# Two decoder normalisations applied on ScalarE instead of VectorE, and the work of all engines put into another order

**Profile.** The page is one execution under the profiler, slowest core; times in us unless marked ns, Lnnn a source line. Parts: engine busy times, 40 slices in busy tenths (PEclk is TensorE's granted clock), DMA queues, the critical chain, the costliest instruction groups (busy, mean ns, idle before and its releaser), DMA issues.

```text
span 4603.6 us, 127406 instructions
## 1 busy us (share of the span) xinstructions
PE 4428.3 (96%) x46160; PEld 3276.2 (71%) x46160; DVE 3798.0 (82%) x6516; ACT 2691.8 (58%) x5570; POOL 910.7 (20%) x1295
## 2 busy tenths in 40 slices
PE   4899999999999999999999999999999999999997
PEld 3677777777777777777777777777777777777775
DVE  4788888888888888888888888888888888888884
ACT  2565666566566556656656656665665665565562
POOL 1112212112122122122122122121121221221220
PEclk7999999999999999999999999999999999999998
DMA  5222222222222222222222222222222222222220
GB/s 178 72 83 71 74 79 75 75 76 79 75 72 80 75 72 79 78 70 77 83 68 77 83 70 75 82 71 74 79 76 75 76 79 73 72 81 76 72 67 22
DMA packets 248557, 353.22 MB, mean 77 GB/s; under 512 B 49952, under 2 KB 116288, under 8 KB 247872
## 3 DMA queue, kind: packets, MB, share of 16 engines
q1 hardware_dynamic: 234832, 340.44, 24.8%
q10 hardware_dynamic: 13680, 12.16, 0.9%
HBM read 331.97 MB, written 16.89 MB: 76 GB/s over the span
## 4 chain that ended last, share of the span: by engine, by line
PE 77%; DVE 14%; ACT 4%; issue 3%; DMA 0%; ACTq 0%; SPq 0%; DVEq 0%; POOL 0%; POOLq 0%
PE GP L654 23%; PE GP L646 15%; PE GP L761 11%; PE SC L716 11%; PE GP L774 6%; PE GP L786 5%; DVE PR L1033 3%; PE SC L697 3%; DVE NM_xa L1015 3%; DVE XN_D L996 2%; PE SC L684 2%; ACT QT_ca L882 2%; PE GP L639 1%; DVE OB L1046 1%; DVE st6D L981 1%
## 5 line engine op out<-in xcount | busy, mean ns | idle before, releaser
L861 ACT ACTIVATE PR<-PR 128x1024 f32<-128x1024 f32 (+2 forms) x768 | 802.8, 1058 | 270.6 <-DVE PR L1026 252.2
L654 PE MATMUL GP<-ff_sb,HID 128*128 128x256 f32 (+1 forms) x3072 | 712.5, 385 | 1.5 <-ACT HID L901 0.9
L654 PEld LDWEIGHTS GP<-ff_sb,HID 128*128 128x128 f32 (+1 forms) x3072 | 562.9, 188 | 113.6 <-issue 36.0
L901 ACT ACTIVATE HID<-GP,col_sb 128x256 f32<-128x256 f32 (+1 forms) x1024 | 357.2, 420 | 455.8 <-PE GP L786 455.8
L786 PE MATMUL GP<-YTF,ff_sb 128*128 128x256 f32 x2048 | 482.5, 384 | 2.0 <-ACT YTF L842 1.1
L1015 DVE TENSOR_REDUCE NM_sa<-SC 128x4 bf16<-128x1024 f32 (+1 forms) x384 | 447.5, 1204 | 22.5 <-PE SC L697 22.5
L786 PEld LDWEIGHTS GP<-YTF,ff_sb 128*128 128x128 f32 x2048 | 385.7, 191 | 65.2 <-issue 12.1
L1026 DVE TENSOR_TENSOR PR<-SC,tk_ca 120x1024 f32<-120x1024 f32 x256 | 306.8, 1220 | 78.2 <-PE SC L716 78.2
L1046 DVE STREAM_TRANSPOSE OB<-GP 128x512 f32<-128x512 f32 x448 | 317.5, 709 | 41.4 <-PE GP L761 41.3
L1026 DVE TENSOR_TENSOR PR<-SC,tk_sa 128x1024 f32<-128x1024 f32 x256 | 301.4, 1219 | 50.0 <-PE SC L716 50.0
L1015 DVE TENSOR_REDUCE NM_ca<-SC 128x8 bf16<-128x960 f32 x256 | 282.0, 1141 | 42.3 <-PE SC L697 42.3
(11 more groups left out here) (181 smaller groups left out, 8804.4 us busy)
## 6 DMA issues: line engine op xcount, KB each, us to landing
w_ring<-in_wm SPq DMA_DIRECT2D x1024, 256.0 KB, 2.7
XT<-in_x_t SPq DMA_DIRECT2D x64, 256.0 KB, 2.8
X<-in_x SPq DMA_DIRECT2D x64, 256.0 KB, 2.7
out<-YF SPq DMA_DIRECT2D x64, 256.0 KB, 2.2
CT<-in_ctxt_t SPq DMA_DIRECT2D x64, 120.0 KB, 2.1
C<-in_ctxt SPq DMA_DIRECT2D x64, 120.0 KB, 2.5
QT_xa<-MT_xa SPq DMA_DIRECT2D x256, 4.0 KB
ff_sb<-in_wff ACTq DMA_DIRECT2D x4, 1024.0 KB, 7.1
```

Source lines behind the costliest of these rows:

```text
L654: i = mm(b_[0:nt, D * t:D * (t + 1)], src[:, k, nt * t:nt * (t + 1)], w[:, k, :], start=k == 0, stop=k == n_k - 1)
L861: nc.scalar.activation(dst, src, ACT.Exp).then_inc(p_ready["sem"][ACT_LAG[s]], 1)
L901: i = nc.scalar.activation(HID[a][:, mi, :], b_[:, n * m:n * (m + 1)], ACT.Relu, bias=col("enc_ff1" if a == "A" else "dec_ff1", mi), scale ...
```

**Old kernel.**

- median of three launches: 4604.52 us (4604.2 to 4606.71)
- the profiled execution, its own time: 4605.44 us
- its span in the trace: 4603.6 us
- PE busy: 4428.3 us, 96%
- DVE busy: 3798.0 us, 82%
- ACT busy: 2691.8 us, 58%
- POOL busy: 910.7 us, 20%
- chain that ended last: PE 77%, DVE 14%, ACT 4%, issue 3%
- mean granted clock of TensorE: 0.989 of full

**Reference program.**

```python
def _L0_xattn_ref(query, key_value, ...):        # query 64x256x256, key_value 64x120x256
    ...
    attn = jax.nn.softmax(scores, axis=-1)
    ...
    x = query + out
    return (x - mu) / jnp.sqrt(var + EPS) * ln_gamma + ln_beta

def _L1_xattn_ref(src, tgt, ...):                # src = context, tgt = result of the layer above
    def _ln(x, s, b):
        m = jnp.mean(x, axis=-1, keepdims=True)
        v = jnp.mean((x - m) ** 2, axis=-1, keepdims=True)
        return (x - m) * jax.lax.rsqrt(v + EPS) * s + b
    ...
    x = src
    x = x + _mha(_ln(x, enc_n1_s, enc_n1_b), _ln(x, enc_n1_s, enc_n1_b), enc_in_w, enc_in_b, enc_out_w, enc_out_b, eb)
    h = _ln(x, enc_n2_s, enc_n2_b)
    memory = x + (jax.nn.relu(h @ enc_ff1_w.T + enc_ff1_b) @ enc_ff2_w.T + enc_ff2_b)
    ...
    y = tgt
    yn = _ln(y, dec_n1_s, dec_n1_b)                                  # the first decoder norm, D1
    y = y + _mha(yn, yn, dec_sa_in_w, dec_sa_in_b, dec_sa_out_w, dec_sa_out_b, sb)
    y = y + _mha(_ln(y, dec_n2_s, dec_n2_b), memory, ...)            # the second, D2
    h = _ln(y, dec_n3_s, dec_n3_b)                                   # the third, D3
    return y + (jax.nn.relu(h @ dec_ff1_w.T + dec_ff1_b) @ dec_ff2_w.T + dec_ff2_b)
```

**Change tried.** The `nx` steps of D1 and D3 go from DVE's list to ACT's. DVE computed (x - mean) * rstd with two tensor_scalar instructions per norm; ACT computes x * rstd + shift with two activations of the same 128x256 tiles, where shift = -mean * rstd comes from POOL in two more instructions of one element a partition, behind the inverse deviation. ACT signals them through semaphores of its own (`xn_by_act`), and the steps that waited for these norms wait on those. The orders of all five lists are new, and nearly every lag is one or two higher because each list begins at another point of the item. At set-up, the loads that stood ahead of the fifth matrix stand ahead of the fourth.

```diff
--- before.py
+++ after.py
@@ -88,36 +88,36 @@
 
 
 PE_ORDER = """
-    v.SA/2 st.SA.1/2 pv.CA.0/3 k.ENC/1 v.ENC/1 st.SA.0/2 q.ENC/1 k.XA/0 o.CA.0/3 o.CA.1/3 mb.ENC.0/1 mx.ENC.0/1
-    q.XA/0 pv.SA.0/2 st.SA.2/2 mt.ENC/1 f2.A/2 pv.SA.1/2 st.ENC.0/1 yt.ff/3 o.SA.0/2 o.SA.1/2 f1.B.3/3 f1.B.0/3
-    mem/2 mx.XA.0/0 f1.B.2/3 yt.CA/2 k.CA/2 mx.XA.1/0 q.CA/2 f1.B.1/3 mb.CA.0/2 mx.CA.0/2 mt.XA/0 v.XA/0
-    pv.ENC.0/1 yt.SA/1 mb.CA.1/2 mx.CA.1/2 q.SA/1 o.ENC/1 st.XA.0/0 k.SA/1 mt.CA/2 st.XA.1/0 f2.B.1/3 mb.SA.2/1
-    mx.SA.2/1 pv.XA.0/0 pv.XA.1/0 v.CA/2 mb.SA.1/1 mx.SA.1/1 f2.B.0/3 et.ff/1 mb.SA.0/1 mx.SA.0/1 o.XA.0/0
-    f1.A.0/1 st.CA.1/2 o.XA.1/0 mt.SA/1 f1.A.1/1 et.ENC/0 st.CA.0/2 pv.CA.1/2
+    mb.SA.0/3 mx.SA.0/3 f1.A.0/3 o.XA.1/2 st.CA.0/4 mt.SA/3 f1.A.1/3 et.ENC/2 pv.CA.1/4 q.XA/1 st.SA.1/3
+    pv.CA.0/4 q.ENC/2 k.ENC/2 st.SA.0/3 v.SA/3 o.CA.0/4 o.CA.1/4 mb.ENC.0/2 mx.ENC.0/2 k.XA/1 pv.SA.0/3
+    st.SA.2/3 mt.ENC/2 f2.A/3 yt.ff/4 pv.SA.1/3 st.ENC.0/2 mem/3 o.SA.0/3 o.SA.1/3 f1.B.0/4 k.CA/3 f1.B.1/4
+    yt.CA/3 mx.XA.1/1 v.ENC/2 q.CA/3 mx.XA.0/1 yt.SA/2 f1.B.2/4 mb.CA.0/3 mx.CA.0/3 mt.XA/1 k.SA/2 v.XA/1
+    mb.CA.1/3 mx.CA.1/3 q.SA/2 pv.ENC.0/2 st.XA.0/1 mt.CA/3 f1.B.3/4 st.XA.1/1 pv.XA.0/1 o.ENC/2 mb.SA.2/2
+    mx.SA.2/2 f2.B.0/4 st.CA.1/3 pv.XA.1/1 o.XA.0/1 v.CA/3 mb.SA.1/2 mx.SA.1/2 et.ff/2 f2.B.1/4
 """
 ACT_ORDER = """
-    st.CA.0.0/3 st.CA.0.1/3 v.SA/2 f1.A.1/2 st.SA.1.0/2 k.ENC/1 st.SA.1.1/2 q.ENC/1 v.ENC/1 qr.ENC/1 k.XA/0
-    st.SA.0.0/2 st.SA.0.1/2 q.XA/0 qr.XA/0 mt.ENC/1 st.SA.2.1/2 st.SA.2.0/2 yt.ff/3 f1.B.0/3 mem/2 f1.B.3/3
-    st.ENC.0.1/1 yt.CA/2 f1.B.2/3 k.CA/2 q.CA/2 qr.CA/2 st.ENC.0.0/1 f1.B.1/3 mt.XA/0 yt.SA/1 v.XA/0 q.SA/1
-    st.XA.0.1/0 st.XA.0.0/0 k.SA/1 st.XA.1.1/0 st.XA.1.0/0 mt.CA/2 qr.SA/1 v.CA/2 et.ff/1 f1.A.0/1 st.CA.1.1/2
-    mt.SA/1 st.CA.1.0/2 et.ENC/0
+    f1.A.0/3 mt.SA/3 f1.A.1/3 st.CA.0.1/4 st.CA.0.0/4 et.ENC/2 q.XA/1 st.SA.1.1/3 st.SA.1.0/3 q.ENC/2 k.ENC/2
+    qr.ENC/2 v.SA/3 st.SA.0.1/3 st.SA.0.0/3 k.XA/1 qr.XA/1 mt.ENC/2 nx.D3/4 st.SA.2.1/3 st.SA.2.0/3 mem/3
+    yt.ff/4 st.ENC.0.1/2 f1.B.0/4 k.CA/3 yt.CA/3 f1.B.1/4 nx.D1/2 q.CA/3 v.ENC/2 qr.CA/3 yt.SA/2 f1.B.2/4
+    mt.XA/1 k.SA/2 v.XA/1 st.ENC.0.0/2 q.SA/2 qr.SA/2 st.XA.0.1/1 st.XA.0.0/1 mt.CA/3 f1.B.3/4 st.XA.1.1/1
+    st.XA.1.0/1 v.CA/3 st.CA.1.0/3 et.ff/2 st.CA.1.1/3
 """
 DVE_ORDER = """
-    st.CA.0.1/3 pv.CA.1/3 st.SA.1.0/2 st.SA.1.1/2 pv.CA.0/3 st.SA.0.0/2 st.SA.0.1/2 kr.ENC/1 o.CA/3 kr.XA/0
-    mx.ENC.0.0/1 mx.ENC.0.1/1 ln.D3/3 st.SA.2.1/2 st.SA.2.0/2 nx.D3/3 pv.SA.0/2 pv.SA.1/2 f2.A/2 st.ENC.0.1/1
-    o.SA/2 ln.D2/2 st.ENC.0.0/1 nx.L0/1 nx.D2/2 mx.XA.0.1/0 mx.XA.0.0/0 ln.D1/1 mx.XA.1.1/0 mx.XA.1.0/0 kr.CA/2
-    nx.D1/1 mx.CA.0.0/2 mx.CA.0.1/2 pv.ENC.0/1 mx.CA.1.1/2 mx.CA.1.0/2 o.ENC/1 ln.E2/1 nx.E2/1 kr.SA/1 ln.E1/0
-    f2.B.1/3 mx.SA.2.0/1 mx.SA.2.1/1 pv.XA.0/0 mx.SA.1.0/1 mx.SA.1.1/1 pv.XA.1/0 mx.SA.0.1/1 mx.SA.0.0/1
-    f2.B.0/3 nx.E1/0 st.CA.1.1/2 o.XA/0 st.CA.1.0/2 ln.L0/0 st.CA.0.0/2
+    f2.B.1/5 mx.SA.0.0/3 mx.SA.0.1/3 ln.E1/2 o.XA/2 ln.L0/2 nx.E1/2 st.CA.0.1/4 nx.L0/2 st.CA.0.0/4 pv.CA.1/4
+    st.SA.1.1/3 st.SA.1.0/3 pv.CA.0/4 st.SA.0.0/3 st.SA.0.1/3 kr.ENC/2 o.CA/4 mx.ENC.0.1/2 mx.ENC.0.0/2 ln.D3/4
+    st.SA.2.1/3 st.SA.2.0/3 pv.SA.0/3 kr.XA/1 f2.A/3 pv.SA.1/3 st.ENC.0.1/2 o.SA/3 ln.D2/3 st.ENC.0.0/2 nx.D2/3
+    ln.D1/2 mx.XA.1.0/1 mx.XA.1.1/1 kr.CA/3 mx.XA.0.0/1 mx.XA.0.1/1 mx.CA.0.1/3 mx.CA.0.0/3 mx.CA.1.0/3
+    mx.CA.1.1/3 kr.SA/2 pv.ENC.0/2 pv.XA.0/1 mx.SA.2.1/2 o.ENC/2 mx.SA.2.0/2 f2.B.0/4 ln.E2/2 st.CA.1.1/3
+    st.CA.1.0/3 nx.E2/2 pv.XA.1/1 mx.SA.1.0/2 mx.SA.1.1/2
 """
 POOL_ORDER = """
-    ln.D3/3 add.dec_ff2/3 add.ca_bo/2 ln.D2/2 affine/1 ln.D1/1 add.sa_bo/1 add.xa_bo/0 ln.E2/1 add.enc_ff2/1
-    ln.E1/0 add.enc_bo/0 ln.L0/0
+    ln.E1/2 ln.L0/2 ln.D3/4 affine/2 add.dec_ff2/4 ln.D2/3 add.ca_bo/3 add.enc_bo/2 ln.D1/2 add.sa_bo/2
+    add.xa_bo/1 ln.E2/2 add.enc_ff2/2
 """
 SP_ORDER = """
-    ldCT/0 ldXT/0 w.k.XA/0 w.o.CA/3 w.q.XA/0 w.o.SA/2 w.k.CA/2 w.q.CA/2 w.v.XA/0 mv.ENC/1 w.q.SA/1 w.o.ENC/1
-    w.k.SA/1 w.v.CA/2 mv.XA/0 ldX/0 w.o.XA/0 w.v.SA/1 w.k.ENC/0 ldC/0 mv.CA/2 w.v.ENC/0 store/3 w.q.ENC/0
-    mv.SA/1
+    store/5 w.k.ENC/2 ldXT/1 ldCT/1 mv.SA/3 w.o.CA/4 w.k.XA/1 w.o.SA/3 w.k.CA/3 w.v.ENC/2 w.q.CA/3 mv.ENC/2
+    w.k.SA/2 w.v.XA/1 w.q.SA/2 w.o.ENC/2 mv.XA/1 w.o.XA/1 ldX/1 w.v.CA/3 w.q.XA/0 mv.CA/3 w.q.ENC/1 w.v.SA/2
+    ldC/1
 """
 
 
@@ -259,7 +259,7 @@
     ordered(PE, PE_LAG, o_steps(a)[-1], ("yt", a), 1)
 ordered(PE, PE_LAG, o_steps(ENC)[-1], ("et", "ff"))
 exclusive((F1A, F2A), (F1B, F2B))
-for l in ("E1", "E2", "L0", "D1", "D2", "D3"):
+for l in ("E1", "E2", "L0", "D2"):
     ordered(DVE, DVE_LAG, ("nx", l), ("ln", l), 1)
 ordered(POOL, POOL_LAG, ("add", "dec_ff2"), ("add", "ca_bo"), 1)
 ordered(POOL, POOL_LAG, ("add", "ca_bo"), ("add", "sa_bo"), 1)
@@ -328,6 +328,7 @@
         mv = {l: sb("mv" + l, [P, TQ, 2]) for l in LNS}
         ve = {l: sb("ve" + l, [P, TQ]) for l in LNS}
         rstd = {l: sb("rstd" + l, [P, TQ]) for l in LNS}
+        shift = {l: sb("shift" + l, [P, TQ]) for l in ("D1", "D3")}
 
         PS_GP = ps("GP", [P, N_GP, 512])
         PS_SC = ps("SC", [P, N_PAIR, 2, 512])
@@ -344,10 +345,10 @@
                 at[x] = lag, n[lag]
             return {"sem": {lag: sem(f"{name}{lag}") for lag in n}, "n": n, "at": at}
 
-        def tiled(name, steps, tiles):
+        def tiled(name, steps, tiles, lags=DVE_LAG):
 
             labels = [(s[1], t) for s in steps for t in range(tiles[s[1]])]
-            return signal(name, {(s[1], t): DVE_LAG[s] for s in steps for t in range(tiles[s[1]])}, labels)
+            return signal(name, {(s[1], t): lags[s] for s in steps for t in range(tiles[s[1]])}, labels)
 
         def of(order, *kinds):
             return [s for s in order if s[0] in kinds]
@@ -369,6 +370,8 @@
         stats = tiled("stats", of(DVE, "ln"), ln_tiles)
         aggr = tiled("aggr", of(DVE, "ln"), ln_tiles)
         xn_ready = tiled("xn_ready", of(DVE, "nx"), ln_tiles)
+        xn_by_act = tiled("xn_by_act", of(ACTE, "nx"), ln_tiles, ACT_LAG)
+        shift_ready = tiled("shift_ready", [s for s in POOL if s in (("ln", "D1"), ("ln", "D3"))], ln_tiles, POOL_LAG)
         eps_added = signal("eps_added", POOL_LAG, of(POOL, "ln"))
         rstd_ready = signal("rstd_ready", POOL_LAG, of(POOL, "ln"))
         pre_added = signal("pre_added", POOL_LAG, of(POOL, "add"))
@@ -546,7 +549,7 @@
                     load_first("ldCT", CT, ctxt_t)
                 elif n == 2:
                     load_first("ldC", C, ctxt)
-                elif n == 4:
+                elif n == 3:
                     load_first("ldX", X, x)
                     for a in range(4):
                         sp.dma_start(wo[:, a].rearrange("p c n -> p (c n)"), wm[:, 4 * a + 3]).then_inc(wo_loaded, 16)
@@ -578,7 +581,7 @@
                         continue
                     if kind == "mv":
                         a = s[1]
-                        while n_loaded_once[0] <= 4:
+                        while n_loaded_once[0] <= 3:
                             ahead_of_matrix(n_loaded_once[0])
                             n_loaded_once[0] += 1
                         wait(sp, (act_done, ("mt", a), seq))
@@ -602,7 +605,7 @@
...
-                        wait(sp, (xn_ready, ("D1", TQ - 1), before(seq)), (pre_added, ("add", "sa_bo"), before(seq)))
+                        wait(sp, (xn_by_act, ("D1", TQ - 1), before(seq)), (pre_added, ("add", "sa_bo"), before(seq)))
...
@@ -728,7 +731,7 @@
                         wait(pe, (xn_ready, ("E1" if a == ENC else "E2", 0), seq), free)
                         i = transposes(b_, XE["E1" if a == ENC else "E2"], LK, 1)
                     elif kind == "yt":
-                        wait(pe, (xn_ready, ({SA: "D1", CA: "D2", "ff": "D3"}[a], TQ - 1), seq), free)
+                        wait(pe, (xn_ready if a == CA else xn_by_act, ({SA: "D1", CA: "D2", "ff": "D3"}[a], TQ - 1), seq), free)
                         i = transposes(b_, YF if a == "ff" else XN["D1" if a == SA else "D2"], P, TQ)
                     elif kind == "q":
                         wait(pe, (loaded["ldXT"], ("ldXT",), seq) if a == XA else
@@ -865,6 +868,14 @@
                         wait(act, (act_done, ("q", a), seq))
                         copy(QR[a][:, :, 0:w], QT[a][:, 0, :, 0:w]).then_inc(qr_ready["sem"][ACT_LAG[s]], 1)
                         continue
+                    if kind == "nx":
+                        src, dst = (X, XN["D1"]) if a == "D1" else (Y[CA], YF)
+                        wait(act, (shift_ready, (a, TQ - 1), seq),
+                             (full, ("yt", SA), before(seq)) if a == "D1" else (loaded["store"], ("store",), before(seq)))
+                        for t in range(TQ):
+                            nc.scalar.activation(dst[:, t, :], src[:, t, :], ACT.Identity, bias=shift[a][:, t:t + 1],
+                                                 scale=rstd[a][:, t:t + 1]).then_inc(xn_by_act["sem"][ACT_LAG[s]], 1)
```

(18 more changed lines are left out.)

**Forecast.** TensorE was taken to bound the kernel, busy 678.85 of 690 us in the middle. Shorter waits less new ones, 34 + 6 - 4 = 36 us less, gave 4568 us, with a range of 4538 to 4600 us.

**Effect.** Change in run time: +2.0%.

The changed kernel took 4694.65 us (median of four launches, 4693.3 to 4699.2), against 4604.74 us for the kernel before in launches beside it: slower by a ratio of 1.0195 (95% interval 1.0183 to 1.0207), 90 us. A gain of 36 us had been forecast. The span of the profiled execution is 4691.5 us against 4603.6. The mean granted clock is 0.988 against 0.989, and 1.00 in the middle of both spans, so the clock does not explain the loss.

A forecast was written before the change was run, and what follows sets the result against it.

The forecast's parts named there:

- The 36 us that the new order was to win: Whole kernel: 34 us from the first two waits plus 6 from the third, less 4 of new waits.
- The old waits: Three TensorE waits of every item, 65 us: transposed D1 33.3, cross-attention's bf16 queries 16.0, first attention's row maxima 15.9.
- TensorE bounds the kernel, and what an order can win is its idle time: Middle of the span: TensorE idle 11.15 of 690 us, 72 us over roughly 4460, about 1.1 us an item.
- The two waits for ScalarE: TensorE's waits for transposed D1 and cross-attention's bf16 queries: more steps in between shrink them from 49 to about 15 us.
- the third: TensorE's wait for the first attention's row maxima: less VectorE work shrinks it from 16 to 10 us.
- New waits come to 4 us: New TensorE waits, above all because D1 passes through GpSimd and a ScalarE that also evicts projections: 4 us.
- VectorE is relieved by 1.6 us an item: Norms D1 and D3: four instructions, 2 x 408 and 2 x 400 ns, leave VectorE; ScalarE gets four about as long.
- The detour through GpSimd and ScalarE as the way to a slower time: D1's path: 1.5 us wait in each of 64 items, old waits shrink only 0.6; about 4662 us; slower 0.12.
- Start, end and set-up unchanged: Start and end, 50 and 74 us, keep their length; moved set-up loads change nothing that TensorE waits for.

**Why the prediction was wrong.**

**The main cause.** The change made the kernel slower, 4604.74 to 4694.65 us, because in two places the new lists let TensorE arrive before the result that it needs. The first is the second decoder norm, D2. From the addition that makes its input to its end VectorE needs 5.17 us for it, as before (5.18), since its two normalising instructions run beside a large GpSimd instruction in both kernels; but the new TensorE list had shortened TensorE's other work in that stretch from 5.70 to 4.23 us, and TensorE waited about 1 us in each of 64 items. With GpSimd's two additions there moved behind the next inverse deviation VectorE needs 3.92 us, and 53 us came back. The second is the third decoder norm, D3. Its normalisation stands in ScalarE's in-order list ahead of two exponentials, where it waits for GpSimd's shift (minus mean times inverse deviation), 94.0 us in 64 items; put behind them (with TensorE's transposes of its result three steps later) it gave back 44 us. Both moves together gave back 96 us, to 4598.23 us, which is the whole loss and a little more. The 36 us that the new order was to win did not appear even then: from the first item to the last that kernel takes 4384.3 us, the kernel before 4383.8. The old waits are gone, but TensorE waits 42.2 us for the PSUM banks that the first attention's row maxima hold, 28 us of it only since the two additions were moved, and 16.7 us for exponentials.

**TensorE bounds the kernel, and what an order can win is its idle time.** Right, and it was also what could be lost: in a stretch of 690 us the idle time went from 11.15 to 22.3 us. (The time between filling and draining, put at 4460 us, is 4480 by the stretches that it names; the 72 us of idle time stay.) Idle time is not all of it: over the whole span TensorE is busy 16.3 us longer with the same instructions, 4428.3 to 4444.6 us, of which the prediction had nothing and whose cause is open. With GpSimd's two additions moved it is busy 4427.4 us.

**The two waits for ScalarE, for the transposed D1 and for the bf16 queries of the decoder's cross-attention, fall from 49 to about 15 us, and the third, for VectorE's row maxima, from 16 to 10.** The direction was right, the first size too small and the second too large. The first two went altogether, from 33.3 and 16.0 us to nothing in the list. The one behind the first attention's row maxima went from 15.9 to 13.6 us. The count of the steps was right but for a name: the second step put between those queries and their scores is the transposes of D1, not the small transpose of the maxima.

**New waits come to 4 us.** This is the step that failed. They came to 128 us: 66.7 for VectorE's normalised D2, 44.5 and 16.5 for ScalarE's exponentials. Less the 52 us by which the old ones fell, that is 76 us more of waits where the sum had 36 us less. The prediction named only the path of the moved D1 as a place for new waits. That path was never short: TensorE waited 0.7 us in all for the D1 that ScalarE normalised, and once, at the start, 5.4 us for its D3. The waits arose in places of which the prediction says nothing. For D2 it would have taken one look at the steps between the self-attention's output and D2's transposes: a feed-forward step, the memory's transposes and one of the score steps had left that stretch and a key projection had come in, while VectorE's 5.18 us in the timeline before, of TensorE's 5.70, left only half a microsecond to spare. For D3 it would have taken a look at the neighbours of the new ScalarE step.

**VectorE is relieved by 1.6 us an item, and ScalarE takes about as much.** VectorE's four instructions went, 93 us of busy time over the span, and it was still 95 us busier. ScalarE's four took 593 ns each and not some 400, 140 us in all; it had the room in sum (busy 2801.3 us of 4691.5), but not at the place of D3. VectorE's part is the second half of the same mistake: a VectorE instruction was priced as if it took the same time wherever it stood. The scaling of the products with the values takes 427 ns in the mean before and 622 after, which is 88 us over 448 instructions; the masked keys of two attentions add 67 us (49.7 to 84.1 and 37.8 to 70.5) and D2's normalisation 20 us. In the timeline each stretched instruction runs beside a GpSimd addition. With only GpSimd's list changed and the same VectorE list, D2's two instructions went from 1032 to 417 ns each and the cross-attention's keys from 696 to 915. With GpSimd's multiplication by gamma and addition of beta moved as well, one of the scalings went from 1.17 to 0.43 us, and another, now beside it, from 0.42 to 0.92. So the length follows what GpSimd runs beside the instruction. A reduction is not stretched: in the kernel before, two row maxima took 2.21 us together, 1.1 us each as in the mean of all (1142 ns), beside a GpSimd addition that began with them:

```profile
2035.06 2.21 DVE L1015 TENSOR_REDUCE NM_xa<-SC 128x8 bf16<-128x960 f32 x2
2035.07 1.28 POOL L1107 TENSOR_TENSOR X<-X,row_sb 128x512 f32<-128x512 f32 x1
```

The Trainium skill, "SBUF — State Buffer", section "Who interferes with whom", gives a rule for it: VectorE and GpSimd share a pair of SBUF ports. A tensor_scalar can enter a two-port mode, and then one of the two engines has the pair for a whole instruction while the other waits; a VectorE instruction with two SBUF inputs contends with GpSimd's reads; and a tensor_reduce never contends on this chip. The traces agree: the keys and the normalisation are tensor_scalar instructions, up to 915 and 1032 ns in the mean, the scaling has two SBUF inputs, and the reduction kept its 1.1 us. In which mode the tensor_scalar instructions ran no trace shows.

**The detour through GpSimd and ScalarE as the way to a slower time.** The prediction named it, a wait of 1.5 us an item for D1, as its strongest rival, at 4662 us. It is not what happened. With the two norms moved and the old orders kept the kernel took 4619.42 us, 0.34% over the kernel before, and with the new orders and both norms left on VectorE it took 4760.75 us, 66 us more than with the norms moved. The move costs little in the old lists and helps in the new ones, where VectorE is the late engine. So the time was outside the range for another reason than the one that the range had allowed for.

**Start, end and set-up unchanged.** Nearly so: of the 88 us between the two spans 94 lie between the first item and the last by VectorE's addition onto Y_sa, and start and end are 6 us shorter together. The largest wait at the start is of the old kind, 10.0 us for the transfer of the first attention's row maxima (9.3 before). What the moved set-up loads did alone was not tried. How much of the 16 us of the moved norms with old orders belongs to the stretched keys and how much to ScalarE's longer work stays open, too. And that a longer stretch of TensorE work in front of D2's transposes would have done as well as the moved addition follows from the timelines, but was not run.

**What to carry to other kernels.**

When the steps of in-order engines are put in another order, list for every hand-over the microseconds of work that the consumer has between its own last contribution and the need, before and after, and compare them with the producer's latency in the trace. Here a margin of half a microsecond became a wait of one in each of 64 items, and undoing it gave back 53 of 90 us. A step that has to wait for a third engine goes behind the work that is ready, not in front of it. And a VectorE instruction has no fixed price when GpSimd runs additions: read the minimum and the mean of its group. A GpSimd addition that is moved away from one such instruction lands beside another, as the 28 us show by which the masked keys were stretched; beside VectorE's reductions, which kept their length, it should cost less, which no run here tried.

**What the runs showed of the hardware.**

ScalarE's normalisation of a 128x256 fp32 tile, SBUF to SBUF, took 593 ns, where VectorE's took 400 to 408 ns alone and up to 1.0 us in the mean beside a GpSimd addition. A GpSimd instruction on one element a partition took 265 ns. On GpSimd the detour adds 0.71 us to a norm's latency: 0.21 us between the inverse deviation and the first of these instructions, and 0.50 us for the two. On ScalarE the pair of activations took 1.09 us, where VectorE's undisturbed pair took 0.73.
